# Attention column sums on TensorE, second group norm from a Gram matrix, and reconstruction in pairs of PSUM banks

**Trace summary.** The page is one execution under the profiler, slowest core; times in us unless marked ns, Lnnn a source line. Parts: engine busy times, 40 slices in busy tenths (PEclk is TensorE's granted clock), DMA queues, the critical chain, the costliest instruction groups (busy, mean ns, idle before and its releaser), DMA issues.

```text
span 764.9 us, 16452 instructions; the slowest of 8 cores (750.5 to 764.9 us)
## 1 busy us (share of the span) xinstructions
PE 634.1 (83%) x7055; PEld 333.2 (44%) x7055; DVE 508.5 (66%) x887; ACT 382.1 (50%) x499; POOL 185.4 (24%) x132
## 2 busy tenths in 40 slices
PE   0437889899998977879988979999888977999994
PEld 0315847373223444334434763765223443434441
DVE  3889584574456889977559885737676779942222
ACT  0466341222325776765765852212344786775553
POOL 1333020212003545430210401102203446430000
PEclk9956999998559999999998999999969998899997
DMA  8700100022562234222236220003472212202222
GB/s 257 246 0 1 31 30 3 1 79 64 163 164 64 55 68 145 61 94 110 73 148 220 84 85 1 3 3 111 146 210 65 55 42 51 55 0 111 111 111 110
DMA packets 28410, 65.55 MB, mean 86 GB/s; under 512 B 5898, under 2 KB 14130, under 8 KB 26930
## 3 DMA queue, kind: packets, MB, share of 16 engines
q1 hardware_dynamic: 27760, 64.35, 26.9%
q10 hardware_dynamic: 578, 0.15, 0.1%
HBM read 35.82 MB, written 17.83 MB: 70 GB/s over the span
## 4 chain that ended last, share of the span: by engine, by line
DVE 41%; PE 38%; issue 8%; ACT 7%; DMA 4%; POOL 2%; DVEq 0%; ACTq 0%; POOLq 0%
PE banks L1347 13%; DVE banks L955 10%; PE banks L1231 4%; DVE feat L997 4%; PE banks L1320 4%; PE banks L1290 3%; DVE bn_s L774 3%; PE banks L1278 3%; PE banks L1289 3%; PE banks L1266 2%; DVE pad L917 2%; DMA pad<-x 2%; DVE small L825 2%; DVE work L842 2%; DVE small L797 2%
## 5 line engine op out<-in xcount | busy, mean ns | idle before, releaser
L1347 PE MATMUL banks<-pix,w 128*128 128x512 f16 x768 | 172.3, 385 | 3.7 <-ACT work L613 3.3
L1320 PE MATMUL banks<-pad,diag 64*64 64x512 f16 x624 | 154.0, 401 | 20.5 <-ACT work L613 14.3
L1322 PE MATMUL banks<-att,diag 64*64 64x512 f16 x624 | 154.2, 401 | 0.0
L1324 PE MATMUL banks<-att,diag 64*64 64x512 f16 x624 | 154.1, 401 | 0.0
L1326 PE MATMUL banks<-pad,diag 64*64 64x512 f16 x624 | 154.1, 401 | 0.0
L1347 PEld LDWEIGHTS banks<-pix,w 128*128 128x128 f16 x768 | 75.5, 100 | 95.2 <-issue 5.6
L1320 PEld LDWEIGHTS banks<-pad,diag 64*64 64x64 f16 x624 | 67.0, 112 | 91.2 <-issue 31.5
L955 DVE SCALAR_TENSOR_TENSOR banks<-feat,small,banks 128x1024 f32<-128x1024 f32 (+1 forms) x80 | 101.4, 1272 | 1.2
L519 POOL TENSOR_TENSOR pix<-work,pix 128x1024 f16<-128x1024 f32 x32 | 68.2, 2132 | 99.0 <-ACT pix L621 99.0
L629 ACT ACTIVATE att<-banks,c,i 128x512 f32<-128x512 f32 x64 | 49.3, 776 | 60.0 <-PE banks L1347 47.9
L600 ACT ACTIVATE pad<-feat,small 128x1024 f16<-128x1024 f32 (+2 forms) x32 | 36.0, 1142 | 64.6 <-PE banks L1326 54.2
(11 more groups left out here) (185 smaller groups left out, 1114.9 us busy)
## 6 DMA issues: line engine op xcount, KB each, us to landing
stage<-x SPq DMA_DIRECT2D x32, 512.0 KB, 4.9
y<-feat SPq DMA_DIRECT2D x64, 256.0 KB, 2.2
att<-pad SPq DMA_DIRECT2D x128, 82.5 KB, 2.1
pad<-x SPq DMA_DIRECT2D x3, 2048.0 KB, 9.3
stage<-x SPq DMA_DIRECT2D x2, 2048.0 KB, 9.5
stage<-x SPq DMA_DIRECT2D x2, 1024.0 KB, 9.0
att<-x SPq DMA_DIRECT2D x1, 2048.0 KB, 22.7
feat<-x SPq DMA_DIRECT2D x1, 2048.0 KB, 22.6
```

What stands on the lines that cost most here:

```text
L1320: mm(out[1][0:H], diag[0:H, t % 2, ws, i, 0, :], img16[0:H, xs, r + HR:r + ROWS, dx:dx + WW], start=first, stop=end)
L1322: mm(out[1][H:P], diag[0:H, t % 2, ws, i, 1, :], swap[0:H, k_sw, xs, dy:dy + HR, dx:dx + WW], start=first, stop=end)
L1324: mm(out[0][0:H], diag[H:P, t % 2, ws, i, 1, :], swap[H:P, k_sw, xs, dy:dy + HR, dx:dx + WW], start=first, stop=end)
L1347: ins = mm(pw_ps[n], w16[:, t, ws, u * P:(u + 1) * P], hid[:, j, t, hs, :], start=(t == 0 and ws + hs == 0), stop=(t == T - 1 and ws == 1))
```

**Old kernel.**

| | us |
|---|---|
| time, median of 3 runs | 762.64 (759.76 to 762.68) |
| the profiled execution's own time | 766.63 |
| its span, slowest of the 8 cores | 764.9 (750.5 to 764.9) |
| PE busy, with keep_warm | 634.1 (83%) |
| DVE busy | 508.5 (66%) |
| ACT busy | 382.1 (50%) |
| POOL busy | 185.4 (24%) |
| chain that ended last | DVE 41%, PE 38%, issue 8%, ACT 7%, DMA 4%, POOL 2% |

**Computes.**

```python
def layer(x, bases, ...):                       # x: (16, 512, 64, 64) f32
    # layer 0
    f = gn(x)                                   # group norm, 32 groups of 16 channels, eps 1e-5
    b = l2norm(bases, axis=1)                   # (C=512, K=64)
    for _ in range(3):
        a  = softmax(f^T b, axis=K)             # (N=4096, K)
        an = a / (1e-6 + a.sum(axis=N))         # column sums of the attention
        b  = l2norm(f an, axis=C)               # (C, K)
    x = x + b a^T                               # reconstruction
    # layer 1
    h = depthwise3x3(gn(x)) ; h = relu(bn1(h + dw_b))
    h = where(amax(h) < 4.0, 0, h)              # per image and channel
    h = relu(bn2(pointwise(h) + pw_b))          # 512 x 512
    h = where(amax(h) < 0.001, 0, h)
    return x + h
```

**Change tried.** The column sums are taken by 1-column matmuls against ones beside each update matmul, and VectorE's reductions of the attention are gone. The attention's Gram matrix (32 matmuls of 128 columns, summed in PSUM) gives, with the bases and the first norm's statistics, mean and variance of all four planes' second norm at once; the accumulating adds' sums and ScalarE's squares are gone. Reconstruction and the add of x go in pairs of banks (1024 pixels, 16 pairs); five pairs come ahead of the first depthwise step, and pair n + 4 in TensorE's step n. The diagonals of the first two planes are made during the attention stages.

```diff
-WARM_LAST = 8
-WARM_RECON = 1
-WARM_SUM = 3
+WARM_GRAM = 4
+WARM_RECON = 6
+WARM_IMAGE = 14
...
-    PRE = 3 * NC
+    NQ = T * NR
+    LEAD = NR + 1
+    PAIR_BANK = [(0, 2, 6, 0, 2)[q] if q < LEAD else 6 for q in range(NQ)]
+    PAIR_FREE = [q - 2 if 3 <= q <= LEAD else max(q, 0) if q > LEAD else 0 for q in range(NQ)]
...
+                for q in range(NR + 2):
+                    load_again(b, q)
                 for n in range(T * NR):
                     swap_rows(b, n)
-                    if n < NR:
-                        load_again(b, T - 1, n)
-                    if not last and n == 10:
-                        sp.wait_ge(x1_ok, nth(x1_ok, b, T * NC))
-                        load_x(b + 1, 0)
+                    if n + NR + 2 < NQ:
+                        load_again(b, n + NR + 2)
+                if not last:
+                    sp.wait_ge(x1_ok, nth(x1_ok, b, NQ))
+                    load_x(b + 1, 0)
...
+                    if s < 2:
+                        diagonals(s)
...
-            def squares(b, t):
-                act.wait_ge(c_nmg, nth(c_nmg, b, t + 1))
-                act.activation(pix32[:, :, t, :], feat[:, t, :].rearrange("p (j m) -> p j m", m=MM),
-                               ACT.Square, bias=nmg[t], accum_out=sq[t]).then_inc(c_sq, 1)
...
+            def image(b, n):
+                t, j = n // NR, n % NR
+                if n == 0:
+                    act.wait_ge(c_pow, nth(c_pow, b, 1))
                     act.wait_ge(a_lov, nth(a_lov, b, T))
                     act.wait_ge(a_lop, nth(a_lop, b, T))
+                act.wait_ge(x1_ok, nth(x1_ok, b, n + 1 + int(j < NR - 1)))
...
+                    image(b, n + NR)
...
-            def total(b, n, g):
-                dve.wait_ge(att_ok, nth(att_ok, b, n + 1))
-                dve.tensor_reduce(asum[:, g, :], attn[g % 2].rearrange("p i k -> p k i"), AX.X,
-                                  ALU.add).then_inc(asum_ok, 1)
+            def totals(b, s):
+                dve.wait_ge(up_ok, nth(up_ok, b, s + 1))
+                dve.tensor_copy(sum_sb, sum_ps).then_inc(scp_ok, 1)
+            def take_gram(b):
+                dve.wait_ge(gram_ok, nth(gram_ok, b, 1))
+                dve.tensor_copy(gram, q_ps).then_inc(gramc_ok, 1)
+            def spread_x(b):
+                dve.tensor_tensor(sd_a, var_at, s_at, ALU.mult).then_inc(sd_ok, 1)
+                dve.wait_ge(sd_ok, nth(sd_ok, b, 1))
+                dve.tensor_tensor(neg_a, nb_at, sd_a, ALU.mult).then_inc(sd_ok, 1)
+            def gram_product(b):
+                dve.wait_ge(gb_ok, nth(gb_ok, b, 1))
+                dve.wait_ge(base_ok, nth(base_ok, b, STAGES))
+                dve.tensor_tensor(prod, gb_ps, base, ALU.mult).then_inc(prod_ok, 1)
+            def take_moments(b):
+                dve.wait_ge(mom_ok, nth(mom_ok, b, 1))
+                dve.tensor_copy(mom, mom_ps).then_inc(momc_ok, 1)
+            def variance_c(b):
+                dve.wait_ge(sd_ok, nth(sd_ok, b, 2))
+                dve.wait_ge(gmom_ok, nth(gmom_ok, b, 1))
+                dve.tensor_scalar(shift, gmom_ps[:, 0:T], INV_N / (BASE_SCALE * ATTN_SCALE), None, ALU.mult)
+                dve.tensor_tensor(cross, gmom_ps[:, T:2 * T], sd_a, ALU.mult)
+                dve.scalar_tensor_tensor(square, gmom_ps[:, 2 * T:3 * T], INV_N / (BASE_SCALE * ATTN_SCALE) ** 2,
+                                         var_at, ALU.mult, ALU.add).then_inc(comb_ok, 1)
+                dve.wait_ge(comb_ok, nth(comb_ok, b, 1))
+                dve.tensor_tensor(mean, shift, neg_a, ALU.subtract)
+                dve.tensor_tensor(shift2, shift, shift, ALU.mult)
+                dve.scalar_tensor_tensor(cross, cross, 2.0 * INV_N / ATTN_SCALE, square,
+                                         ALU.mult, ALU.add).then_inc(comb_ok, 1)
+                dve.wait_ge(comb_ok, nth(comb_ok, b, 2))
+                dve.tensor_tensor(var_c, cross, shift2, ALU.subtract).then_inc(c_var, 1)
...
+            def add_x(b, q):
+                t, j = q // NR, q % NR
+                px = slice(j * CH, (j + 1) * CH)
+                dve.wait_ge(xr_in[j], nth(xr_in[j], b, t + 1))
+                dve.wait_ge(rec_ok, nth(rec_ok, b, q + 1))
                 dve.scalar_tensor_tensor(
-                    feat[:, t, j * MM:(j + 1) * MM], mm_ps[(t * NC + j) % 6] if t * NC + j < PRE else rc_ps,
-                    1.0 / (BASE_SCALE * ATTN_SCALE), stage[:, j * MM:(j + 1) * MM], ALU.mult, ALU.add,
-                    accum_out=sums[t][:, j:j + 1]).then_inc(x1_ok, 1)
-            def sum_c(b, t):
-                dve.wait_ge(x1_ok, nth(x1_ok, b, (t + 1) * NC))
-                dve.tensor_reduce(sm1[t], sums[t], AX.X, ALU.add).then_inc(c_sum, 1)
-            def mean_c(b, t):
-                dve.wait_ge(c_gm, nth(c_gm, b, t + 1))
-                dve.tensor_scalar(mean[t], mean_ps[t], INV_N, None, ALU.mult)
-                dve.tensor_scalar(nmg[t], mean_ps[t], -INV_N, None, ALU.mult).then_inc(c_nmg, 1)
-            def var_c_(b, t):
-                dve.wait_ge(c_gv, nth(c_gv, b, t + 1))
-                dve.tensor_scalar(var_c[t], var_ps[t], INV_N, EPS_GN, ALU.mult, ALU.add).then_inc(c_var, 1)
-            def params_c(b, t):
-                dve.wait_ge(c_pow, nth(c_pow, b, t + 1))
-                dve.tensor_scalar(rim[t], mean[t], s_c[t], None, ALU.mult).then_inc(c_rim, 1)
-                dve.tensor_scalar(tap_v[t], taps[:, t, 1:9:3], s_c[t], None, ALU.mult)
-                dve.wait_ge(c_rim, nth(c_rim, b, 4 * t + 1))
-                dve.tensor_copy(rim16[:, 0:1], rim[t]).then_inc(c_rim, 1)
-                dve.tensor_scalar(rim_v[t], taps[:, t, 1:9:6], rim[t],
-                                  None, ALU.mult)
-                dve.tensor_scalar(c1n[t], tsum[:, t:t + 1], rim[t], c1[:, t:t + 1], ALU.mult, ALU.add)
-                dve.wait_ge(c_rim, nth(c_rim, b, 4 * t + 2))
-                dve.tensor_copy(rim_hl[t][:, 0:1], rim16[:, 0:1]).then_inc(c_rim, 1)
-                dve.wait_ge(c_rim, nth(c_rim, b, 4 * t + 3))
-                dve.tensor_scalar(rim_hl[t][:, 1:2], rim[t], rim_hl[t][:, 0:1], None, ALU.subtract).then_inc(c_rim, 1)
-                dve.wait_ge(c_rim, nth(c_rim, b, 4 * t + 4))
+                    feat[:, t, px].rearrange("p (a m) -> p a m", m=MM), pair_ps[q], 1.0 / (BASE_SCALE * ATTN_SCALE),
+                    stage[:, px].rearrange("p (a m) -> p a m", m=MM), ALU.mult, ALU.add).then_inc(x1_ok, 1)
...
+            def params_c(b):
+                dve.wait_ge(c_pow, nth(c_pow, b, 1))
+                dve.tensor_tensor(rim, mean, s_c, ALU.mult).then_inc(c_rim, 1)
+                dve.tensor_tensor(tap_v, taps[:, :, 1:9:3], s_c.unsqueeze(2).to_broadcast([P, T, 3]), ALU.mult)
+                dve.wait_ge(c_rim, nth(c_rim, b, 1))
+                dve.tensor_copy(rim16, rim).then_inc(c_rim, 1)
+                dve.tensor_tensor(rim_v, taps[:, :, 1:9:6], rim.unsqueeze(2).to_broadcast([P, T, 2]), ALU.mult)
+                dve.tensor_tensor(c1n, tsum, rim, ALU.mult).then_inc(c_rim, 1)
+                dve.wait_ge(c_rim, nth(c_rim, b, 3))
+                dve.tensor_copy(rim_hl[:, :, 0], rim16)
+                dve.tensor_tensor(rim_hl[:, :, 1], rim, rim16, ALU.subtract)
+                dve.tensor_tensor(c1n, c1n, c1[:], ALU.add).then_inc(c_rim, 1)
...
-                    c = PRE + 2 * n + i
-                    if i < 2 and c < T * NC:
-                        add_x(b, c // NC, c % NC)
-                    if i == 1 and n in (0, 3, 7):
-                        var_c_(b, (n + 1) // NR + 1)
-                    if i == 1 and n in (4, 8):
-                        params_c(b, n // NR + 1)
-                if t + 1 < T:
-                    if n == 0:
-                        params_c(b, 1)
-                    image_low(b, t + 1, j)
-                if n == 0:
-                    mean_c(b, 2)
-                if n == 4:
-                    mean_c(b, 3)
-                if n == 3:
-                    sum_c(b, 3)
+                        tap_v[:, t, k // 3:k // 3 + 1], acc, ALU.mult, ALU.add).then_inc(tap_ok, 1)
+                if NR <= n + NR - 1 < T * NR:
+                    image_low(b, n + NR - 1)
+                if n + LEAD < NQ:
+                    add_x(b, n + LEAD)
...
+                gram_product(b)
+                add_x(b, 0)
+                take_moments(b)
+                variance_c(b)
+                add_x(b, 1)
+                params_c(b)
+                rim_c(b, 0)
+                add_x(b, 2)
+                image_low(b, 0)
+                rim_c(b, 1)
+                add_x(b, 3)
+                image_low(b, 1)
+                rim_c(b, 2)
+                rim_c(b, 3)
+                image_low(b, 2)
+                add_x(b, 4)
+                image_low(b, 3)
...
+                    mm(sum_ps, a_hl[:, nt].rearrange("p s k -> p (s k)"), ones16,
+                       start=(nt == 0), stop=(nt == NT - 1), skip_group_check=True)
...
+            def gram_a(b):
```

(197 more changed lines are left out.)

80 lines of the change are left out of this document (26 added, 54 removed).

**Predicted.** The prediction put three changed stretches on the chain of waits, with VectorE pacing the softmax and binding the depthwise steps. Savings of 2 x 4.5 + 22 + 13 + 2 x 9 = 62 us gave 700 us, range 683 to 720.

**Outcome.** New time over old: 0.9475, so faster.

| | before | after |
|---|---|---|
| time, median us | 762.66 (759.76 to 763.55) | 721.90 (719.90 to 724.79) |
| the profiled execution's own time | 766.63 | 724.79 |
| its span, slowest core (all cores) | 764.9 (750.5 to 764.9) | 723.1 (714.1 to 723.1) |
| PE busy, us | 634.1 | 623.4 |
| DVE busy, us | 508.5 | 471.0 |

The ratio is 0.9475, with a 95% interval of 0.9432 to 0.9517: the kernel is 40.8 us faster. The forecast was 700 us with a range of 683 to 720, so the direction was right and the size was not.

What follows compares the result with a forecast made beforehand.

Steps and rivals of the forecast that it cites:

- The stretch before the steps: From last base to first depthwise matmul: 39 and 30 us fall to 17, saving 22 and 13 us in the two images.
- The attention stages: Attention: VectorE paces the softmax; without its reductions a group drops until TensorE paces, saving 4.5 us an image.
- The depthwise steps: Depthwise steps, bound by VectorE: added adds against removed parameters and squares, 98 us against some 107, saving 9 us an image.
- The rival: Depthwise steps: adds enter where VectorE has no idle time, each step 2 us longer, about 767 us; slower given 0.02.

**Why the prediction missed in size.**

The kernel became 40.8 us faster (762.66 to 721.90 us); 62 us were forecast. The main cause, worth 20.4 us, is that five pairs of banks instead of twelve pass through TensorE and VectorE before the depthwise steps may start. The gain is made in two places and is shown there: in the median of the eight cores the stretch from the last base to the first depthwise matmul fell by 8.9 and 10.3 us in the two images, and the depthwise steps by 11.6 and 10.4 us. This schedule is half of the whole: with twelve pairs of banks reconstructed ahead of the steps instead of five, everything else as in the change, the kernel took 742.25 us instead of 721.90. The other half, from the 763.11 us that the kernel before took beside it to 742.25, came with the rest of the change, above all ScalarE's new order (12.4 us, below), and all of it in the steps (107.5 to 91.5 us); the stretch ahead of them was even longer in that kernel than before (37.1 against 30.1 us).

- **The stretch before the steps, forecast 35 us for both images, measured 19. This is the step that failed most.** Its start was wrong for a sum: the 39 us of the first image were read from the slowest core, whose granted clock was 0.51 there, while the other seven cores took 29.6 to 31.0 us at about 0.8. The slowest core of the changed kernel took 23.5 us there, 16 less, but the time kept little of it: that core still lies 7 us above the median core (723.1 against 716.0 us), as the slowest core before lay 9 us above it (764.9 against 755.9). Its end was wrong too: 17 us were counted from VectorE's chain and 20.5 to 21.2 measured, because TensorE works in order and had 26 keep_warm matmuls, whose results nobody uses, ahead of the fourth pair, the fifth and the first step. On the slowest core these took 8.5 us, 5.3 of them at half clock (six took 2.67 us there; fourteen took 3.13 us at full clock). With the 26 left out the stretch took 16.1 us, close to the 17 forecast, and the kernel 715.39 us.
- **The attention stages, forecast 9 us for both images, measured 0** (start to last base 183.5 and 183.2 us; the second image's stretch 211.4 and 211.3). The forecast counted 4.5 us an image for VectorE's reductions alone, and with the sums alone moved to TensorE those stretches did fall by 4.1 and 4.7 us in the median core, and the time from 763.11 to 759.87 us. It stops there, since logits and updates leave TensorE no gap (11.9 us busy of 11.9 in the updates). The failure is what the forecast put at nothing, the rest of the change in the same stages. Logits at a clock of 0.87 took 12.9 us instead of 11.6, in one to three stages of every core. GpSimd's diagonals beside VectorE made an addition of one column take 0.82 us instead of 0.16, and the way from a stage's last update to the next logits 0.5 us longer, twice an image. The Gram matmuls lengthened the way from the last update to the last base from 6.2 to 7.4 us. In the first image these are 1.3, 1.0 and 1.2 us of the 3.8 us by which this stretch is longer than with the sums alone (183.2 against 179.4 us); they are read from the traces, and none was taken out by itself. The Trainium skill, SBUF — State Buffer, section "Who interferes with whom", says that a VectorE instruction with two SBUF inputs contends with a GpSimd instruction that reads SBUF; the addition has two such inputs, and the trace agrees with its 0.82 us.
- **The depthwise steps, forecast 18 us for both images, measured 22: right in size, wrong in part of the reason.** The account of VectorE's work balanced as said: adds came, parameters and partial sums left, and it is busy 88.5 us before and 88.3 after. But a full VectorE was not what bound the steps; it idled 19.0 of 107.5 us, and now 7.7 of 96.0. Two causes of that idle time were shown. ScalarE made the next plane's piece ahead of the ReLU and so held it until TensorE's next step had ended: putting that order back in the kernel with twelve pairs ahead, and VectorE's half of the piece with it, lengthened the steps from 91.5 to 97.0 us and the time from 742.25 to 754.61 us, and taking it out of the kernel before gave 4 us an image. ScalarE's squares, which the forecast named, gave 3 us an image when left out of the kernel before. Between 107.5 us and 97.0 us, with the old order in both, some 7 us are left after the squares. Part of them goes with TensorE's clock, which rose from 0.94 to 0.98 in the steps: in the kernel with the sums alone two cores with the same depthwise work took 107.5 us at 0.93 and 104.7 at 0.98. That the rest is the per-plane sums, parameters and their waits was not tried alone, and neither was why the clock rose.
- **The rival, that a VectorE without idle time would give the gain back, did not come**, but it has a price: with five pairs ahead the steps are 4.4 us longer than with twelve (95.9 and 91.5 us), against 15 to 16 us saved ahead of them. How much of the 15 to 16 is the adds and matmuls, how much the clock (0.76 in the stretch with twelve pairs, 0.83 with five) and how much the order of the transfers, which held TensorE for 3.6 us, stays open.

**What to carry to other kernels.**

Read a stretch on all cores before its length goes into a sum: here one core in eight had 39.7 us where the rest had 30, and the difference was its clock, not the work. When work moves to a stage with a full TensorE, add up that engine's busy time there first, and count what else the change puts into the same stage. In an in-order queue, filler that keeps the clock up is on the path once the wait that it filled is gone, even where it does keep the clock up; size it again after every change that shortens the wait. And of two instructions on one engine, put first the one that somebody else waits for.

**What the runs showed of the hardware.**

- The granted clock of TensorE fell to half for 3.4 us at the beginning of some logits passes of the changed kernel though the engine had had no gap in them (12.90 us busy of 12.90, clock 0.87); ahead of the pass it had done short f32 matmuls, transposes and keep_warm (15.07 us busy of 16.9). It happened on all eight cores in the second image's second stage and on six of them in the first image's third; in the second and third stages of the kernel before, and of the one with the sums alone, it happened on none. The Trainium skill, TensorE: Matmul & The Clock Gate, section "What's actually happening", names two states, 1.2 and 2.4 GHz, and the rows agree: 512 columns of keep_warm took 2.67 / 6 = 0.44 us in one stretch and 3.13 / 14 = 0.22 us in the next.
- The same instructions had very different clocks on the cores of one run: 0.51 on core 7 against 0.77 to 0.83 on the other seven, from 186 to 214 us.
- On the slowest core of the changed kernel the clock was half from 191.7 us for 13.7 us. Ahead of the fall the engine did twelve f32 products of one column each (188.3 to 192.0 us); during it ran three pairs of reconstruction and twelve keep_warm matmuls. In the same stretch of the first image four other cores, with the same instructions, had the half clock for only 6.8 us. Without the keep_warm matmuls it lasted 13.7 us on seven of eight cores, so on most cores they did bring the clock back sooner; what they cost in TensorE's order was more (721.90 against 715.39 us).
- A tiny VectorE operation with two SBUF inputs is not tiny beside GpSimd: 0.16 us alone, 0.82 us during the diagonals. The reciprocal behind it, with one input, took 0.16 us in either case.
